# Maxima of two gathered tiles a stage ahead, and a reordered start of the first attention layer

## The chip, the cores and the metric

The kernel runs on one core of one Trainium2 chip. The metric is the device time of one execution in microseconds; of several runs the median is given.

## The reference

Eight graphs (B = 8) of N = 1024 nodes with C = 128 features go through four residual layers with a layer norm and a ReLU in front of each. All graphs go through all layers independently of one another.

```python
h = jnp.maximum(_layernorm(x), 0.0); x = x + L0(adj, h)   # max over <= 25 gathered neighbours, then a linear layer, ReLU
h = jnp.maximum(_layernorm(x), 0.0); x = x + L1(h, adj)   # additive attention, relu logits, ELU
h = jnp.maximum(_layernorm(x), 0.0); x = x + L2(h, adj)   # additive attention, leaky-relu logits
h = jnp.maximum(_layernorm(x), 0.0); x = x + L3(h, adj)   # 8-head dot-product attention, out projection
# L0: feats = X[idx]  (S = 25 lowest-numbered neighbours); agg = feats.max(axis=2); relu([X, agg] @ W + b)
# L1: e = relu(f_src[:, :, None] + f_dst[:, None, :]); att = softmax(where(adj > 0, e, -9e15)); elu(att @ h)
# L3: masked scores are -inf, so a row without neighbours becomes NaN; in L1 and L2 it attends evenly
```

## The kernel before

**Pipeline.** Work goes in stages, one for each graph g. In stage g the dense layers L1, L2 and L3 of graph g run; beside them L0 of the next graph a = g + 1 (gather, maximum, linear layer), and for graph n = g + 2 the layer norm of its input and the neighbour lists. Each engine has its own hand-written order (`stages` of VectorE, ScalarE and TensorE, `both` of SyncE and GpSimd); `beside(...)` calls a step of graph a, `ahead(...)` one of graph n. Engines meet only through counting semaphores, and each executes strictly in its order, so a wait in front of one step holds up everything behind it on that engine.

**Gather and maxima.** GpSimd does nothing but gather: for each of the T = 8 tiles of 128 nodes it issues 25 indirect DMAs (L438, `gather`), each fetching one neighbour row for 128 nodes into `rows[:, t % 2]`. There are two such buffers; tile t may be gathered only when `rows_used` says that the maxima of tile t - 2 have been taken. VectorE takes them with `reduce_rows(g, t)`, five instructions (L642 to L656, `fold_rows` parts 0, 1, 2). TensorE then transposes the result (`agg_T`) and multiplies (`agg_out`, L1415 to L1417; L1417 adds the bias b), and VectorE adds the residual (`finish_rows`, L666). In stage g the maxima of graph a are taken at these places: tile 0 at the end of the stage before (`ahead(reduce_rows, 0)`); tiles 1 and 2 in pieces between the logits of L1 (`beside_first`); tile 3 after L1's output; tile 4 after L2's; tiles 5, 6, 7 between the maxima of L3's heads. The neighbour lists of graph n are made in ten pieces for each of four pairs of tiles; the last pair (`lists(3, ...)`) is finished after `normalise`, at the stage's end.

**L1 and L2.** `add_rows` writes the node term into two PSUM banks (L1473). `add_max` lets VectorE run over eight tiles (L731) and a short chain (L738 to L750) to a shift for each row, split into three bf16 parts `c3`; `c_rows` transposes it on TensorE (L1501), `add_row` copies it (L755). Then `add_logits` makes eight logit tiles (L765) in turns with `add_attend` on TensorE: bias and mask into PSUM (L1545, L1547), and the weighted sums of the exponentials (L1519, `weigh`). `mask_T` transposes the eight adjacency tiles (L1445) and ScalarE copies them (L1092). A row without neighbours gets even weights: its indicator row `erow` times the column sums `colsum` (L1494) is added in `empty_sums` (L1528), since all of its exponentials are zero.

**End of a stage.** `project` on TensorE transposes the heads' sums (L1656), puts the bias bo into PSUM (L1661), transposes the attention output (L1667), and multiplies with Wo (L1674); VectorE's `last_residual` (L887) adds x and the NaN column and writes `xo`, which SyncE stores. Then `add_max` of the next stage follows on VectorE.

## Time and profile before

| | us |
|---|---|
| median of 3 runs (2828.23 to 2852.01) | 2833.89 |
| the profiled execution, whole | 2841.72 |
| its span, first to last instruction | 2839.9 |

| engine | busy us | share of span |
|---|---|---|
| TensorE, matmuls | 2097.6 | 74% |
| VectorE | 1992.7 | 70% |
| GpSimd (gather) | 1570.1 | 55% |
| ScalarE | 1218.1 | 43% |

No engine is busy throughout; the shares are averages over stages whose parts have different limits. In the rows below, PE is TensorE (PEld its weight loads), DVE VectorE, ACT ScalarE, POOL GpSimd, SP SyncE; L642 is line 642 of the kernel. A bracket at the end of a row gives how long the engine stood idle before it and what ended that.

### The profile page before, as it was taken

Reading aid. Unit: us, or ns where it says so; the run is one execution under the profiler, and the core shown is the slowest. Engines: PE = TensorE matmul, PEld = TensorE weight load, DVE = VectorE, ACT = ScalarE, POOL = GpSimd, SP = SyncE. Lnnn points to the kernel's source line nnn. Section 1 sums busy time; section 2 is a strip of 40 time slices with the busy share of each in tenths; the row PEclk is TensorE's granted clock in tenths of the full one; section 3 lists DMA queues with packets and bytes.
Section 4 is the critical chain, followed back from the end, with each engine's and each line's share of the span. In section 5 each row is a group of like instructions: output and inputs, shape, how many; then the busy total and the mean of one; then the engine's idle time right before and its main releaser. Section 6 shows DMA issues by size and latency. Waiting matters only on the chain.

```text
span 2839.9 us, 41155 instructions
## 1 busy us (share of the span) xinstructions
PE 2097.6 (74%) x12074; PEld 1056.1 (37%) x12074; DVE 1992.7 (70%) x6129; ACT 1218.1 (43%) x1489; POOL 1570.1 (55%) x1608
## 2 busy tenths in 40 slices
PE   2111456899679877998679867997789867997798
PEld 1100334235423454336423444325523443335323
DVE  8433447887688867886688868887788757745563
ACT  3200223366326723474326723474336622573254
POOL 4777777664767457654767457655766376300000
PEclk9999877799769977898769977899779876997799
DMA  5556337733574437623674437633683347310100
GB/s 166 116 64 50 82 58 90 94 87 84 73 102 70 108 50 103 89 83 75 74 100 70 107 53 105 89 83 79 73 112 73 61 46 94 37 53 1 26 20 8
DMA packets 121937, 213.59 MB, mean 75 GB/s; under 512 B 41508, under 2 KB 67240, under 8 KB 121704
## 3 DMA queue, kind: packets, MB, share of 16 engines
q0 software_dynamic: 51200, 104.96, 34.7%
q1 hardware_dynamic: 59752, 70.77, 8.0%
q10 hardware_dynamic: 10752, 35.13, 3.7%
q8 instruction: 100, 1.64, 0.2%
q14 instruction: 133, 1.09, 0.1%
HBM read 176.75 MB, written 8.39 MB: 65 GB/s over the span
## 4 chain that ended last, share of the span: by engine, by line
PE 46%; issue 17%; POOL 16%; DVE 11%; ACT 6%; DMA 4%; ACTq 1%; DVEq 0%; POOLq 0%; SPq 0%
POOL rows L438 16%; PE ps L1635 8%; PE ps L1622 7%; PE ps L1624 7%; PE ps L1598 7%; PE ps L1519 5%; DVE junk L842 3%; ACT U L1187 3%; PE ps L1545 2%; PE ps L1584 2%; DMA rows<-hscr,idx 2%; PE ps L1547 1%; ACT U L1173 1%; DMA U<-parts 1%; PE ps L1562 1%
## 5 line engine op out<-in xcount | busy, mean ns | idle before, releaser
L438 POOL DMA_INDIRECT rows<-hscr,idx x1600 | 1568.9, 981 | 871.8 <-issue 708.0
L1187 ACT ACTIVATE U<-ps 128x1024 f32<-128x1024 f32 x512 | 521.6, 1024 | 354.8 <-PE ps L1624 343.4
L850 DVE CUSTOM_DVE_ANT_0 junk<-ps,mb 128x512 bf16<-128x512 f32 x768 | 511.2, 691 | 145.0 <-PE ps L1598 138.9
L1622 PE MATMUL ps<-U 99*128 99x512 bf16 x1024 | 396.8, 387 | 18.0 <-ACT U L1173 15.8
L1624 PE MATMUL ps<-mT,identbig 128*128 128x512 fp8e4 x1024 | 395.1, 386 | 0.0
L1598 PE MATMUL ps<-U 96*128 96x512 bf16 x768 | 298.5, 391 | 13.5 <-DVE mxp L850 5.5
L1635 PE MATMUL ps<-U,vaug 128*17 128x512 f32 x2048 | 270.0, 598 | 36.3 <-ACT U L1187 35.6
L1519 PEld LDWEIGHTS ps<-haug,U 128*128 128x128 f32 x2048 | 276.2, 209 | 3.7
L1519 PE MATMUL ps<-haug,U 128*128 128x131 f32 x2048 | 276.6, 294 | 0.0
L642 DVE TENSOR_TENSOR rows<-rows 128x1536 f32<-128x1536 f32 x64 | 112.3, 1754 | 224.2 <-DMA rows<-hscr,idx 224.2
L765 DVE SCALAR_TENSOR_TENSOR U<-U,dcs,ps 128x1024 f32<-128x1024 f32 x128 | 163.1, 1277 | 106.1 <-PE ps L1547 90.5
L1409 PE MATMUL ps<-ident,agg 128*128 128x128 f32 x64 | 20.4, 319 | 245.9 <-DVE xA L666 215.4
L1584 PE MATMUL ps<-U 96*128 96x512 bf16 x256 | 129.7, 622 | 79.8 <-DMA U<-parts 55.6
L1598 PEld LDWEIGHTS ps<-U 96*128 96x128 bf16 x768 | 74.6, 97 | 287.4 <-DVE mxp L850 231.4
L842 DVE CUSTOM_DVE_ANT_0 junk<-ps,mb 128x1024 bf16<-128x1024 f32 x128 | 151.7, 1222 | 36.9 <-PE ps L1584 32.3
L1622 PEld LDWEIGHTS ps<-U 99*128 99x128 bf16 x1024 | 100.8, 98 | 198.1 <-issue 82.1
L731 DVE CUSTOM_DVE_ANT_0 junk<-ps,mb 128x1024 bf16<-128x1024 f32 x128 | 148.9, 1219 | 20.8 <-PE ps L1473 17.6
L1131 ACT ACTIVATE U<-U,dcs 128x1024 f32<-128x1024 f32 x64 | 73.5, 1148 | 194.5 <-DVE U L765 194.4
L1173 ACT ACTIVATE U<-ps 3x1024 bf16<-3x1024 bf16 x64 | 64.7, 1012 | 213.8 <-PE ps L1607 212.5
L1131 ACT ACTIVATE U<-U 128x1024 f32<-128x1024 f32 x64 | 67.6, 1057 | 201.8 <-DVE U L765 201.6
L1068 ACT ACTIVATE aggT<-ps 128x128 f32<-128x128 f32 x64 | 17.6, 275 | 301.8 <-PE ps L1409 269.5
L1463 PE MATMUL ps<-ident,outT 128*128 128x128 f32 x192 | 43.9, 403 | 134.6 <-DVE outT L709 130.7
(181 smaller groups left out, 3099.6 us busy)
## 6 DMA issues: line engine op xcount, KB each, us to landing
adjk<-in_adj SPq DMA_DIRECT2D x64, 512.0 KB, 5.8
adjm<-in_adj ACTq DMA_DIRECT2D x64, 512.0 KB
rows<-hscr,idx POOLq DMA_INDIRECT x1600
U<-parts SPq DMA_DIRECT2D x720, 32.0 KB
x<-in_x SPq DMA_DIRECT2D x8, 512.0 KB, 7.8
hscr<-hA SPq DMA_DIRECT2D x8, 512.0 KB, 3.4
out_x<-U SPq DMA_DIRECT2D x8, 512.0 KB, 4.0
U<-parts ACTq DMA_DIRECT2D x48, 32.0 KB
```

What stands on the lines that cost most here:

```text
L438: pool.indirect_dma_start(out=rows[:, t % 2, k * C:(k + 1) * C], out_offset=None, in_=hscr[par][:, :], in_offset=bass.IndirectOffsetOnAxis ...
L731: V.tensor_tensor_reduce(out=junk[:, t % 2, :], in0=banks(MXB), in1=mb[:, t, :], scale=1.0, scalar=-HUGE, op0=ALU.add, op1=ALU.max, accum_ ...
L765: V.scalar_tensor_tensor(out=Z[:, jt % 2, :], in0=NS, scalar=dcs[:, 0, jt:jt + 1], in1=banks(2 * (jt % 2)), op0=ALU.max, op1=ALU.add).then ...
L842: V.tensor_tensor_reduce(out=junk[:, v % 2, :], in0=banks(2 * (v % 2)), in1=mb[:, t, :], scale=1.0, scalar=-HUGE, op0=ALU.add, op1=ALU.max ...
L850: V.tensor_tensor_reduce(out=junk[:, 0, n * HALF:(n + 1) * HALF], in0=ps[:, MXB + n, :], in1=mb[:, t, n * HALF:(n + 1) * HALF], scale=1.0, ...
L1187: A.activation(PT3[:, n % 2, 2 * m:2 * m + 2, :], ps[:, 2 * m:2 * m + 2, :], ACT.Exp).then_inc(p_ready.sem, 1)
L1519: last = M(o, PT[:, jt, t * P:(t + 1) * P], haug[:, jt, :], start=False, stop=(jt == T - 1 and t == t1 - 1))
L1584: last = M(ps[:, 2 * (v % 2) + n, :], stackq[0:KQ, h, t * P:(t + 1) * P], stackk[0:KQ, h, n * HALF:(n + 1) * HALF], start=True, stop=True)
L1598: M(ps[:, MXB + n, :], stackq[0:KQ, h, t * P:(t + 1) * P], stackk[0:KQ, h, n * HALF:(n + 1) * HALF], start=True, stop=True).then_inc(mx_fu ...
L1622: M(o, stackk[0:KS, h, k * P:(k + 1) * P], stackq[0:KS, h, ih * HALF:(ih + 1) * HALF], start=True, stop=False)
L1624: last = M(o, identbig[:, :], mT[:, k, ih * HALF:(ih + 1) * HALF], start=False, stop=True)
L1635: last = M(ps[32 * c:32 * c + VW, OUTB, :], vaug[:, k, grp * GH + c // 2, :], PT3[:, n % 2, c, :], start=(k == 0), stop=(k == T - 1), tile ...
```

## The change

1. The maxima of tile 1 of graph n are taken at the end of the stage before (`ahead(reduce_rows, 1)`), behind `normalise`; in exchange the last pieces of `lists(3, ...)` go into the next stage, between L1's logits. Tile 1's pieces vanish from `beside_first` except in the first stage; the last piece of tile 2 moves inside it.
2. `last_residual` goes from the stage's end to behind the first logits of the next stage; the store follows it (`store_last`). `xo` moves to another quarter of `U2`.
3. `add_rows(0)` and the mask transposes 2 and 3 go ahead of the out projection (`out_project`); the mask transposes alternate between two PSUM banks (`mbank`). `trans_hA`, `agg_T(0)`, `agg_out(0)` go behind the bias of the first logits, and `c_rows` waits for fewer steps.
4. In L1 an empty row is made even by adding 2^100 to its source term (`bigb` x `erowb` in `add_sources`), which cancels the mask's -2^100; `colsum` and `empty_sums` stay in L2 only.
5. The biases b and bo, before one row in f32, are three bf16 rows (`brow3`), prepared once.
6. `junk`, the unread output of the maxima, is laid into other tiles.

```diff
@@ -164,10 +165,12 @@
...
 mT = sb("mT", [P, T, N], FP8)
-junk = sb("junk", [P, 2, N], BF16)
+junk = sb("junk", [P, N], BF16)
 ecol = sb("ecol", [P, T], BF16)
...
 erow = sb("erow", [1, N])
+erowb = sb("erowb", [1, N], BF16)
+bigb = sb("bigb", [1, P], BF16)
 lnB = sb("lnB", [P, T, 12])
...
@@ -191,8 +194,10 @@
...
 attT = U2[:, N:2 * N]
-xo = U2[:, 2 * N:3 * N].rearrange("p (t c) -> p t c", t=T)
+xo = U2[:, 3 * N:4 * N].rearrange("p (t c) -> p t c", t=T)
 parts = sb("parts", [P, 2, 3, N], BF16)
+junk_add = parts[:, 0, 0:2, :]
+junk_first = U2[:, 0:N].bitcast(BF16).rearrange("p (b n) -> p b n", b=2)
 vaug = sb("vaug", [P, T, H, VW])
...
@@ -209,6 +214,14 @@
...
     return ps[:, b, :].bitcast(BF16)
+
+def zbank(l, jt):
+
+    return 2 * ((jt + 1 - l) % 2)
+
+def mbank(jt):
+
+    return (ABANK, OUTB)[jt % 2]
...
@@ -376,6 +391,10 @@
...
+    def store_last(g):
+        sp.wait_ge(xo_ready.sem, xo_ready.before(g, 1))
+        sp.dma_start(out[g - 1, :, :].rearrange("(t p) c -> p t c", p=P), xo).then_inc(o_stored.sem, 16)
+
     def store(g):
...
@@ -401,16 +420,21 @@
...
             load_x(n, par, g)
-            for t in range(T - 2):
+            load_adj(n, 0)
+            load_adj(n, 1)
+        if not_first(g):
+            store_last(g)
+        if n is not None:
+            for t in range(2, T - 2):
                 load_adj(n, t)
...
                 load_adj(n, t)
-        store(g)
     graphs(sp, first, both)
+    store(B - 1)
     sp.wait_ge(o_stored.sem, 16 * B)
...
@@ -762,8 +795,10 @@
...
                 dve.wait_ge(pt_ready.sem, pt_ready.of(g, n - 1))
+            elif n == 0 and not_first(g):
+                dve.wait_ge(y3_full.sem, y3_full.before(g, 1))
             V.scalar_tensor_tensor(out=Z[:, jt % 2, :], in0=NS, scalar=dcs[:, 0, jt:jt + 1],
-                                   in1=banks(2 * (jt % 2)), op0=ALU.max, op1=ALU.add).then_inc(z_ready.sem, 1)
+                                   in1=banks(zbank(l, jt)), op0=ALU.max, op1=ALU.add).then_inc(z_ready.sem, 1)
             beside_tile(jt)
...
@@ -780,6 +815,8 @@
...
             dve.wait_ge(x_taken.sem, x_taken.of(g, 1))
+            if not_first(g):
+                dve.wait_ge(o_stored.sem, o_stored.before(g, 16))
             for t0, t1, pv in pvs:
...
@@ -881,8 +918,8 @@
...
-    def last_residual(g):
-        dve.wait_ge(y3_full.sem, y3_full.of(g, 1))
+    def last_residual(done):
+        dve.wait_ge(y3_full.sem, done)
         for t in range(T):
...
@@ -900,20 +937,33 @@
...
             if jt == 0:
+                if not_first(g):
+                    last_residual(y3_full.before(g, 1))
+                empties_nan(g)
+            elif jt == 1:
+                if is_first(g):
+                    beside(fold_rows, 1, 0)
                 ahead(stats_A, par)
-            elif jt in (1, 2):
-                beside(fold_rows, 1, jt - 1)
-                if jt == 2:
-                    beside(finish_rows, 0, 1 - par)
+            elif jt == 2:
+                if is_first(g):
+                    beside(fold_rows, 1, 1)
+                else:
+                    beside(lists, 3, 1 - par, ROUNDS + 2, ROUNDS + 4)
+                beside(finish_rows, 0, 1 - par)
             elif jt == 3:
-                beside(fold_rows, 1, 2)
+                if is_first(g):
+                    beside(fold_rows, 1, 2)
+                else:
+                    beside(lists, 3, 1 - par, ROUNDS + 4)
                 ahead(scales_A)
...
             elif jt == 5:
+                beside(fold_rows, 2, 1)
+            elif jt == 6:
                 ahead(make_key, 0, ABANK)
-            elif jt == 6:
-                beside(fold_rows, 2, 1)
+            else:
+                beside(fold_rows, 2, 2)
...
@@ -924,11 +974,9 @@
...
         add_row(g, 0)
-        empties_nan(g)
         if is_first(g):
...
         add_logits(g, 0, beside_first)
-        beside(fold_rows, 2, 2)
         ahead(make_key, 1, ABANK)
...
@@ -967,8 +1015,9 @@
...
         normalise(g)
-        ahead(lists, 3, par, ROUNDS + 2)
-        last_residual(g)
+        ahead(reduce_rows, 1)
+        if a is None:
+            last_residual(y3_full.of(g, 1))
...
@@ -1034,7 +1083,8 @@
...
         act.wait_ge(erow_full.sem, erow_full.of(g, 1))
-        A.activation(erow[:, :], bankb(ABANK)[0:1, :], ACT.Copy).then_inc(erow_ready.sem, 1)
+        A.activation(erow[:, :], bankb(ABANK)[0:1, :], ACT.Copy)
+        A.activation(erowb[:, :], bankb(ABANK)[0:1, :], ACT.Copy).then_inc(erow_ready.sem, 1)
...
@@ -1116,12 +1166,10 @@
...
         act.wait_ge(ns_full.sem, ns_full.of(g, l + 1))
-        if l == 0:
-            if not_first(g):
-                act.wait_ge(o_stored.sem, o_stored.before(g, 16))
-        A.activation(NS, banks(0), ACT.Copy).then_inc(ns_ready.sem, 1)
-        act.wait_ge(cs_full.sem, cs_full.of(g, l + 1))
-        A.activation(colsum[:, :], ps[0:1, OUTB, CS:CS + AW], ACT.Copy).then_inc(cs_ready.sem, 1)
+        A.activation(NS, banks(0 if l else 2), ACT.Copy).then_inc(ns_ready.sem, 1)
+        if l == 1:
+            act.wait_ge(cs_full.sem, cs_full.of(g, 1))
+            A.activation(colsum[:, :], ps[0:1, OUTB, CS:CS + AW], ACT.Copy).then_inc(cs_ready.sem, 1)
...
@@ -1231,15 +1281,16 @@
...
         mask_T(g, 2)
+        mask_T(g, 3)
         add_evac(g, 0)
-        mask_T(g, 3)
+        mask_T(g, 4)
+        mask_T(g, 5)
         add_rows_evac(g, 0)
-        for t in range(EARLY, T):
-            mask_T(g, t)
+        mask_T(g, 6)
+        mask_T(g, 7)
         beside(evac_hA)
...
             beside(evac_agg, 0)
-        take_x(g)
         add_exp(g, 0, bits_first)
...
@@ -1414,7 +1468,7 @@
...
         M(o, aggT[:, :], w0[:, 1, :], start=False, stop=False)
-        M(o, ones[0:1, :], b0r[:, :], start=False, stop=True).then_inc(l0_full.sem, 1)
+        M(o, ones3[:, 0:P], brow3[:, 0, :], start=False, stop=True).then_inc(l0_full.sem, 1)
...
@@ -1435,15 +1489,15 @@
...
             pe.wait_ge(erow_ready.sem, erow_ready.of(g, 1))
-        elif jt < EARLY:
-            pe.wait_ge(mT_made.sem, mT_made.of(g, jt))
-        elif jt == EARLY:
-            pe.wait_ge(ns_ready.sem, ns_ready.of(g, 1))
-        elif jt >= EARLY + 2:
+        elif jt == 1:
+            if not_first(g):
+                pe.wait_ge(out_evac.sem, out_evac.before(g, NG))
+        else:
             pe.wait_ge(mT_made.sem, mT_made.of(g, jt - 1))
+            if jt == 5:
+                pe.wait_ge(proj_act.sem, proj_act.of(g, 1))
         for t in range(T):
-            last = pe.transpose(bankb(ABANK if jt < EARLY else jt % 2)[:, t * P:(t + 1) * P], mb[:, t, jt * P:(jt + 1) * P],
-                                identb[:, :])
+            last = pe.transpose(bankb(mbank(jt))[:, t * P:(t + 1) * P], mb[:, t, jt * P:(jt + 1) * P], identb[:, :])
         last.then_inc(mT_full.sem, 1)
...
@@ -1474,6 +1528,8 @@
...
     def add_proj(g, l):
+        if l == 0:
+            pe.wait_ge(mT_made.sem, mT_made.of(g, 4))
         for n, (t0, t1) in enumerate(ADD_TILES):
...
@@ -1481,15 +1537,18 @@
...
     def add_sources(g, l):
-        if l == 0 and not_first(g):
-            pe.wait_ge(xo_ready.sem, xo_ready.before(g, 1))
+        if l == 0:
+            pe.wait_ge(proj_act.sem, proj_act.of(g, 1))
         for n in range(2):
-            last = M(ps[:, n, :], wsrc[l][:, :], hT[:, n * HALF:(n + 1) * HALF], start=True, stop=True)
+            half = slice(n * HALF, (n + 1) * HALF)
+            last = M(ps[:, (0 if l else 2) + n, :], wsrc[l][:, :], hT[:, half], start=True, stop=(l == 1))
+            if l == 0:
+                last = M(ps[:, 2 + n, :], bigb[:, :], erowb[:, half], start=False, stop=True)
         last.then_inc(ns_full.sem, 1)
-    def add_colsum(g, l):
-
-        pe.wait_ge(proj_act.sem, proj_act.of(g, l + 1))
+    def add_colsum(g):
+
+        pe.wait_ge(proj_act.sem, proj_act.of(g, 2))
         for jt in range(T):
...
@@ -1529,24 +1588,32 @@
...
         if l == 0:
-            pe.wait_ge(mT_made.sem, mT_made.of(g, T))
+            pe.wait_ge(mT_made.sem, mT_made.of(g, 2))
         apart(pe)
         masks(0)
-        masks(1)
-        pe.wait_ge(cs_ready.sem, cs_ready.of(g, l + 1))
-        empty_sums(0)
-        beside_tile(-1)
+        if l == 1:
+            masks(1)
+            pe.wait_ge(cs_ready.sem, cs_ready.of(g, 1))
+            empty_sums(0)
+            beside_tile(-1)
         c_rows(g, l)
...
                 pe.wait_ge(z_ready.sem, z_ready.of(g, l * T + jt - 1))
+            elif l == 0 and jt == 1:
+                beside_tile(-1)
+                pe.wait_ge(mT_made.sem, mT_made.of(g, T))
+                if not_first(g):
+                    pe.wait_ge(xo_ready.sem, xo_ready.before(g, 1))
+                apart(pe)
+                masks(1)
             for n in range(2):
...
@@ -1658,7 +1725,7 @@
...
                 for n in range(2):
-                    M(ps[:, n, :], ones[0:1, :], bor[:, :].rearrange("p (a c) -> p a c", a=1).broadcast_to([1, 4, C]),
+                    M(ps[:, n, :], ones3[:, 0:P], brow3[:, 1:2, :].broadcast_to([3, 4, C]),
                       start=True, stop=False)
...
@@ -1687,27 +1754,30 @@
...
             mask_T(g, 1)
-        add_rows(g, 0)
-        mask_T(g, 2)
+            add_rows(g, 0)
+            mask_T(g, 2)
+            mask_T(g, 3)
         add_proj(g, 0)
-        mask_T(g, 3)
+        mask_T(g, 4)
+        mask_T(g, 5)
         add_sources(g, 0)
-        add_colsum(g, 0)
-        for t in range(EARLY, T):
-            mask_T(g, t)
-        beside(trans_hA)
-        if not_first(g):
-            beside(agg_T, 0)
+        mask_T(g, 6)
+        mask_T(g, 7)
...
                 beside(agg_out, 0)
-            elif jt == -1 and not (q == 0 and is_first(g)):
-                beside(agg_out, 2 * q)
-            if jt == 2:
+            elif jt == -1:
+                if q == 0:
+                    beside(trans_hA)
+                if q == 0 and not_first(g):
+                    beside(agg_T, 0)
+                if q == 1 or not_first(g):
+                    beside(agg_out, 2 * q)
+            if jt == 3 - q:
                 ahead(word_T_beside, 2 * q, a, 2 * q + 1)
-            if jt == 4:
+            if jt == 5 - q:
                 ahead(words, 2 * q, ABANK)
...
@@ -1756,14 +1826,13 @@
...
         attend(g, NG - 1, turns)
-        def next_graph(step):
-            if step == 0:
-                beside(mask_T, 0)
-            if step == 2:
-                beside(trans_x, 0)
-                beside(mask_T, 1)
-
-        project(g, next_graph)
+        project(g, lambda half: beside(mask_T, 0) if half == 0 else None)
+        beside(trans_x, 0)
+        beside(mask_T, 1)
+        beside(add_rows, 0)
+        beside(mask_T, 2)
+        beside(mask_T, 3)
+        out_project(g)
```

## Rows read from the trace of the kernel before

**Rows 1.** Windows, two stages: us, busy PE PEld DVE ACT POOL, PEclk, DMA, GB/s

```profile
976.26:1292.66 316.40, 259.37 (x1508) 130.42 (x1506) 248.17 (x762) 150.72 (x185) 193.37 (x200) 0.84 0.50 84
2548.98:2834.11 285.13, 237.70 (x1284) 111.13 (x1282) 158.83 (x426) 116.17 (x131) 0.00 (x0) 0.86 0.06 14
```

**Rows 2.** Timeline of VectorE (start us, us): tile 3's maxima in three stages

```profile
736.55 1.76 DVE L642 TENSOR_TENSOR rows<-rows 128x1536 f32<-128x1536 f32 x1 [13.15 <-DMA rows<-hscr,idx]
...
1051.50 1.76 DVE L642 TENSOR_TENSOR rows<-rows 128x1536 f32<-128x1536 f32 x1 [13.06 <-DMA rows<-hscr,idx]
...
2312.85 1.76 DVE L642 TENSOR_TENSOR rows<-rows 128x1536 f32<-128x1536 f32 x1 [12.96 <-DMA rows<-hscr,idx]
```

**Rows 3.** Timeline of GpSimd: tile 1's last issue, tile 3's first and last

```profile
933.46 0.99 POOL L438 DMA_INDIRECT rows<-hscr,idx  x1 [0.30 <-issue]
...
1012.39 0.94 POOL L438 DMA_INDIRECT rows<-hscr,idx  x1 [28.19 <-issue]
...
1044.71 0.94 POOL L438 DMA_INDIRECT rows<-hscr,idx  x1 [0.30 <-issue]
```

**Rows 4.** Timeline of VectorE from one stage's end into the next stage

```profile
969.59 0.47 DVE L564 MAX8 vals<-key 128x8 f32<-128x128 f32 x2
...
976.26 2.16 DVE L887 SCALAR_TENSOR_TENSOR U<-ps,nancol,xB 128x128 f32<-128x128 f32 x8 [4.14 <-PE ps L1674]
978.33 1.21 DVE L731 CUSTOM_DVE_ANT_0 junk<-ps,mb 128x1024 bf16<-128x1024 f32 x1
...
997.00 0.68 DVE L755 COPY c3row<-ps 3x1024 bf16<-3x1024 bf16 x1 [7.52 <-PE ps L1501]
...
998.90 1.28 DVE L765 SCALAR_TENSOR_TENSOR U<-U,dcs,ps 128x1024 f32<-128x1024 f32 x1 [0.94 <-PE ps L1545]
...
1001.65 1.26 DVE L765 SCALAR_TENSOR_TENSOR U<-U,dcs,ps 128x1024 f32<-128x1024 f32 x1
...
1011.37 0.29 DVE L656 TENSOR_TENSOR agg<-rows 128x128 f32<-128x128 f32 x1
...
1107.90 1.75 DVE L642 TENSOR_TENSOR rows<-rows 128x1536 f32<-128x1536 f32 x1
```

**Rows 5.** Timeline of TensorE over both attention layers of one stage

```profile
968.39 1.98 PE L1661 MATMUL ps<-bor,ones 1*128 1x512 f32 x4
...
987.44 0.61 PE L1398 MATMUL ps<-ident,hA 128*128 128x128 f32 x4
...
990.65 0.33 PE L1409 MATMUL ps<-ident,agg 128*128 128x128 f32 x1 [0.69 <-ACT hTA L1062]
...
995.95 1.01 PE L1501 MATMUL ps<-identb,c 128*3 128x128 bf16 x8
...
999.42 2.39 PE L1528 MATMUL ps<-colsum,erow 1*128 1x131 f32 x10
...
1028.09 0.27 PE L1409 MATMUL ps<-ident,agg 128*128 128x128 f32 x1
...
1029.37 0.48 PE L1417 MATMUL ps<-b0r,ones 1*128 1x128 f32 x2
...
1040.35 2.88 PE L1473 MATMUL ps<-outT,wdst 128*128 128x512 f32 x4
...
1055.97 0.45 PE L1409 MATMUL ps<-ident,agg 128*128 128x128 f32 x1 [7.35 <-DVE xA L666]
...
1074.88 3.70 PE L1519 MATMUL ps<-haug,U 128*128 128x131 f32 x16
...
1089.57 0.38 PE L1545 MATMUL ps<-c3row,onesb 3*128 3x512 bf16 x1
...
1090.11 1.95 PE L1519 MATMUL ps<-haug,U 128*128 128x131 f32 x16
```

**Rows 6.** Windows, two stretches of the second attention layer; columns as in rows 1

```profile
1056.00:1076.00 20.00, 13.63 (x49) 8.64 (x50) 16.98 (x42) 4.29 (x6) 15.12 (x17) 0.50 0.51 49
1080.00:1096.00 16.00, 16.00 (x121) 12.34 (x121) 12.53 (x40) 8.85 (x11) 12.04 (x14) 1.00 0.58 119
```

58 lines of the change are left out of this document (37 added, 21 removed).

## Prediction

> **What bounds the kernel.** I read the windows by stage first. A whole stage takes 316.4 us, and in it no engine is full: TensorE 259, VectorE 248, GpSimd 193; the last stage, which has no gather, no lists and no maxima beside it, takes 285.1 [rows 1]. So a stage is a chain of waits across engines, and the reader should look for its largest single holes. The chain of waits names one in each stage: GpSimd idle, then its 25 issues, the landing, then VectorE's maxima. The timelines show the same. VectorE stands 13.06 us in front of tile 3's maxima (from 1038.44 to 1051.50) because the rows have not landed; this recurs in the six stages that have a gather beside them and are not the first, 76.6 us in all, 13.15 in the first of them and 12.96 in the last [rows 2]. The gather is late by order, not by rate: GpSimd stood 28.19 us before tile 3's first issue at 1012.39 [rows 3], and that issue comes just behind the end of tile 1's maxima at 1011.66, which frees the buffer [rows 4]. From first issue to the maxima it is 39.1 us (1012.39 to 1051.50).
>
> The second hole is the start of the first attention layer. VectorE's chain to the row shifts ends at 989.48 (997.00 less 7.52), but TensorE reaches their transposition only at 995.95 [rows 4, 5]: it is 6.5 us behind, with mask transposes, column sums, `trans_hA`, `empty_sums` and `agg_out` queued in front of it.
>
> **Tile 1's maxima ahead.** They move behind `normalise`, into the place of the last list pieces (969.59 to 972.12; VectorE then idles 4.14 us until the out projection ends) [rows 4]. They cost about 4.1 us: tile 3's, from 1051.50 to TensorE's release at 1055.97, took 4.4 with `finish_rows` [rows 2, 5]. The cover is that idle time and the displaced 2.5 us of lists; without it, 4.1 us would stand on the path. They need tile 1's rows: its last issue ends at 934.45 and landing takes 6.8 us (1044.71 to 1051.50) [rows 2, 3], so about 941.2, 28 us early.
>
> Tile 3's gather can then start right behind tile 2's, at 984.2 (1012.39 less 28.19), and is usable 39.1 us later, at 1023.3 [rows 2, 3]. VectorE wants it at 1038.4, or up to 9 us sooner if the first layer gains what is worked out below: slack 6 to 15 us. What is late next? Behind the maxima and `finish_rows` stands the second layer's `add_max`, which also needs `add_rows`, ending at 1043.23 [rows 5]. VectorE would be free at 1038.44 + 4.4 = 1042.9. So it goes on at 1043.3 in place of 1056.0: 12.7 of the 13.06 us are kept. Over six stages 76.6 - 6 x 0.36 = 74.5 us.
>
> The wait could reappear a tile on. Tile 4's gather waits for tile 2's maxima, now the last piece between the logits, by 1024 even without any gain (before TensorE's `agg_T` at 1028.09); 39 us later is 1063, and tile 4's maxima are due at 1107.90, or some 20 us earlier [rows 4, 5]. That leaves 25 us. Tiles 5 to 7 follow VectorE's own order, which shifts with everything else. The lists of tiles 6 and 7, later by a layer's start, are needed only behind that.
>
> **The start of the first layer.** Gains: the 6.5 us that TensorE is behind, as column sums, first `empty_sums` and `trans_hA` to `agg_out` leave the queue ahead of `c_rows`; and 2.2 us, as `add_max` at 978.33 no longer stands behind `last_residual` (2.16) [rows 4]. Together 8.7 us until the first logits. Losses: what left the queue now stands between first and second logits, which were 2.75 us apart (998.90 to 1001.65) [rows 4]. `trans_hA` with its copies to the end of `agg_T` took 3.5 us (987.44 to 990.98), `agg_out` 1.5 more (1028.09 to 1029.85, without `agg_T`), then four bf16 matmuls of 0.38 us, about 1.5 [rows 5]: 6.8 with the handover, so 4.0 lost. `last_residual`, on which the second logits wait too, hides in these. On VectorE 4.1 us of maxima leave the layer, 2.5 of lists and 2.2 of residual enter, and on TensorE the second `empty_sums` (2.39) leaves [rows 4, 5]: about even, less 1 to 2 us because the first key is now made behind the seventh logits, and TensorE's next word transposition waits for that key. Net I take 3 us a stage; bounds 0, if the inserted steps eat it all, and 8.7, if they hide. Six stages give 18. The last stage has none of the inserted steps: I take 5 of 8.7.
>
> **Cheaper biases.** L1661 took 1.98 us; two bf16 matmuls of the same width take 0.76 [rows 5]. The half of `normalise` that runs beside it covers part: 0.7 us a stage. L1417 took 0.48; a quarter of 0.38 replaces it: 0.3 to 0.4 for each tile, on the path in the four tiles inside the heads' loop at most. I take half of that. For about seven stages 8 us in all (bounds 0 and 12). SyncE's store moves past two adjacency loads and now follows the first logits; what overwrites `xo` is the layer's output `y`, written behind all eight logits, some 30 us on (998.90 to 1029.85) [rows 4, 5], so the store has that long; if it took longer, `add_out` would wait. New copies of biases are made in the prelude, which waits for gathers: nothing. The second small copy of the empty row on ScalarE and the relocated junk: nothing, being under the heads' tail.
>
> **Sum.** 74.5 + 18 + 5 + 8 = 105.5 us. Against the profiled execution's own 2841.72 us this gives 2736; the median of the runs is 7.8 us lower, so 2833.9 - 105.5 = **2728 us**.
>
> **Rivals.**
> *The clock stays up as well.* In the second layer TensorE idles 7.35 us, then runs at a granted clock of 0.50, the 1.2 GHz level, from 1056 to 1076, and at 1.00 from 1080 [rows 5, 6]. A weighting turn costs 3.70 us at the one and 1.95 at the other [rows 5]. With tile 3 on time that idle goes; one or two turns at full clock return 1.75 to 3.5 us a stage, 10 to 21 in six: about 2710. Against: VectorE paces these turns as well, and TensorE may still idle at the layer norm before. The Trainium skill, "TensorE: Matmul & The Clock Gate", section "What's actually happening", says that the slow state is the default and that activity releases it. By that rule this rival would hold, and it does agree with the drop behind the idle time here.
>
> *The first layer turns into the bound.* The inserted chain, the residual, the lists and the later key could cost not 3 us less but 7 more a stage, if all three (4.0, 2.2, about 1) add up with nothing of the 8.7 kept. Then 74.5 + 8 - 42 = 40 us: 2793. Against: the 6.5 us are plain queueing ahead of `c_rows`.
>
> *The wait returns at another tile.* If the landing takes 15 us longer in the busier stretch, or VectorE comes that early, tile 3 or 4 is late again and only the 31 us of the other terms remain: 2803, or nearer to no change. Against: the slack of 6 to 25 us.
>
> *Slower than before.* VectorE, at the stage's end, stands in front of tile 1's maxima because its rows are late; behind it `add_max` and with it the whole next layer waits. The slack is 28 us [rows 3, 4]. It decides from there: each further microsecond costs six, and to be over 1% slower (28 us) tile 1 must be late by 28 + (105 + 28) / 6 = 50 us. Time then 2862 or more. Tile 1 is issued right behind tile 0, so only a gather well below its rate does this.
>
> **Chances.** The forecast 0.66 (own range 2705 to 2760), the clock rival 0.16, the first layer 0.06, the returning wait 0.08 (half of it within 1%), slower 0.04. The range takes in the first two and their bounds: below, 74.5 + 6 x 6 + 8 + 12 + 21 = 152, so 2682, rounded out to 2675; above, 74.5 with a small loss in the first layer, 2770, rounded to 2775. It leaves out 0.18. 1% is about what a measurement of this kernel can tell from no change; faster by more 0.92, within 0.04, slower 0.04.
>
> **What would show it.** Right: no VectorE wait for rows at L642 outside the first stage; GpSimd's idle before tile 3 under 1 us; stages of about 295 to 300 us; first logits 8 us nearer to the heads' end, and second logits 6 to 7 us behind the first. Wrong: a VectorE wait for rows at tile 1, 3 or 4; first-layer turns longer than now; or the second layer's `c_rows` late on TensorE, which would put the saved 12.7 us back into its queue.

## The result and the profile after

The changed kernel takes 2743.9 us (median of 4 runs, 2740.45 to 2753.43) where the kernel before takes 2838.75 in the same comparison (4 runs, 2828.23 to 2852.01). The ratio is 0.9665, with a 95% interval of 0.9638 to 0.9691: 95 us, or 3.4%, less. The forecast was 2728, with a range of 2675 to 2775. The profiled execution is the longest of the four, 2753.43 us with a span of 2751.3.

A whole stage and the last stage of the changed kernel, by windows, followed by two stretches behind the end of the first attention layer (busy time of each engine, then the granted clock of TensorE, DMA share, GB/s). They answer to [rows 1] and [rows 6]:

```profile
957.00:1257.26 300.26, 251.44 (x1472) 122.35 (x1470) 248.53 (x763) 151.71 (x187) 196.46 (x201) 0.86 0.54 89
2453.98:2737.52 283.54, 233.02 (x1278) 106.60 (x1276) 159.19 (x426) 121.66 (x142) 0.00 (x0) 0.86 0.06 14
1012.00:1028.00 16.00, 6.64 (x27) 4.39 (x26) 13.81 (x46) 4.18 (x8) 12.65 (x12) 0.61 0.19 46
1040.00:1052.00 12.00, 10.86 (x47) 7.98 (x48) 9.15 (x25) 5.93 (x8) 9.26 (x10) 0.50 0.86 101
```

The windows of [rows 1] run from one residual to the next, these from one normalisation to the next. Taken that way before too, the stage lost 17.8 us (318.07, from 967.06 to 1285.13, to 300.26) and the last one 1.7 (285.26 to 283.54). VectorE's work is unchanged (248), so what went is waiting.

GpSimd's timeline in the same stage, against [rows 3]; tile 2's first issue, the change from tile 2 to tile 3 (the 25th and 26th issue) and from tile 3 to tile 4:

```profile
942.99 0.94 POOL L462 DMA_INDIRECT rows<-hscr,idx  x1 [18.80 <-DVE agg L689]
...
973.96 0.94 POOL L462 DMA_INDIRECT rows<-hscr,idx  x1 [0.30 <-issue]
975.21 0.94 POOL L462 DMA_INDIRECT rows<-hscr,idx  x1 [0.30 <-issue]
...
1006.89 0.94 POOL L462 DMA_INDIRECT rows<-hscr,idx  x1 [0.30 <-issue]
1010.00 0.94 POOL L462 DMA_INDIRECT rows<-hscr,idx  x1 [2.17 <-issue]
```

The 28.19 us ahead of tile 3 are gone. Its last issue starts at 1006.89; [rows 2, 3] have 6.8 us from that start to usable rows (1044.71 to 1051.50), so its rows are there at about 1013.7.

VectorE in the same stage, against [rows 2, 4]: normalisation, tile 1's maxima (L675 to L689), the logits maxima of the first layer, its shift rows, its first two logits with the residual between them, then tile 3's maxima and the second layer's logits maxima:

```profile
957.00 0.36 DVE L911 RECIPROCAL rdh<-ps 128x32 f32<-128x32 f32 x1 [1.13 <-PE ps L1723]
959.52 1.75 DVE L675 TENSOR_TENSOR rows<-rows 128x1536 f32<-128x1536 f32 x1
...
963.35 0.29 DVE L689 TENSOR_TENSOR agg<-rows 128x128 f32<-128x128 f32 x1
964.66 1.22 DVE L764 CUSTOM_DVE_ANT_0 parts<-ps,mb 128x1024 bf16<-128x1024 f32 x1 [1.02 <-PE ps L1527]
...
975.71 0.18 DVE L783 TENSOR_TENSOR c<-csc,c 128x8 bf16<-128x8 f32 x1
976.59 0.68 DVE L788 COPY c3row<-ps 3x1024 bf16<-3x1024 bf16 x1 [0.70 <-PE ps L1560]
978.03 1.28 DVE L800 SCALAR_TENSOR_TENSOR U<-U,dcs,ps 128x1024 f32<-128x1024 f32 x1 [0.76 <-PE ps L1612]
979.23 2.15 DVE L924 SCALAR_TENSOR_TENSOR U<-ps,nancol,xB 128x128 f32<-128x128 f32 x8
...
985.56 1.28 DVE L800 SCALAR_TENSOR_TENSOR U<-U,dcs,ps 128x1024 f32<-128x1024 f32 x1 [3.66 <-PE ps L1612]
...
1023.05 1.75 DVE L675 TENSOR_TENSOR rows<-rows 128x1536 f32<-128x1536 f32 x1
...
1028.98 1.23 DVE L764 CUSTOM_DVE_ANT_0 parts<-ps,mb 128x1024 bf16<-128x1024 f32 x1 [1.61 <-PE ps L1527]
```

Neither tile 1's nor tile 3's maxima carry a bracket: nothing is waited for. Tile 3's are asked for at 1023.05, 9.4 us behind the landing estimated above. The shift rows follow their chain at once (0.70 us, where it was 7.52), and the residual runs in the gap between the first and second logits.

TensorE beside it, against [rows 5]: the first layer's row matmuls, the out projection behind them, transposition of the shift rows, first logits, the steps that now stand behind these, and then the second layer:

```profile
962.53 1.98 PE L1527 MATMUL ps<-outT,wdst 128*128 128x512 f32 x4 [0.28 <-ACT outT L1157]
...
965.25 2.00 PE L1742 MATMUL ps<-wT,U 128*128 128x128 f32 x16
...
975.95 0.61 PE L1560 MATMUL ps<-identb,c 128*3 128x128 bf16 x8 [0.56 <-DVE c L783]
977.33 0.60 PE L1612 MATMUL ps<-c3row,onesb 3*128 3x512 bf16 x2 [0.78 <-DVE c3row L788]
977.86 0.90 PE L1452 MATMUL ps<-ident,hA 128*128 128x128 f32 x4
...
983.24 0.28 PE L1471 MATMUL ps<-brow,ones 3*128 3x128 bf16 x1
...
1023.28 1.94 PE L1517 MATMUL ps<-ident,outT 128*128 128x128 f32 x8 [8.99 <-DVE outT L742]
1025.06 3.78 PE L1527 MATMUL ps<-outT,wdst 128*128 128x512 f32 x4
...
1040.37 1.01 PE L1560 MATMUL ps<-identb,c 128*3 128x128 bf16 x8 [3.05 <-DVE c L783]
...
1048.06 3.70 PE L1578 MATMUL ps<-haug,U 128*128 128x131 f32 x16
```

The same matmuls (L1527) take 1.98 us in the first layer and 3.78 in the second, where TensorE had idled 8.99 us ahead of them.

To see where the 95 us lie, each stage can be cut at landmarks that both timelines have. The table has means over the six middle stages (the second to the seventh), in us, worked out from the timelines of the profiled executions, one for each kernel; the kernels of the experiments stand in it too. A stage starts with VectorE's first L911 row; the logits are VectorE's L800 rows, the end of a layer is the end of TensorE's last weighted sums (L1578), and the head scores are TensorE's L1651 (line numbers of the changed kernel).

| kernel | normalise to 1st logits | 1st to 2nd logits | to end of 1st layer | to 1st logits of 2nd layer | to end of 2nd layer | to first head scores | to next normalise | stage |
|---|---|---|---|---|---|---|---|---|
| before | 30.39 | 3.12 | 26.32 | 41.58 | 28.55 | 24.43 | 159.45 | 313.85 |
| changed | 22.40 | 7.38 | 26.69 | 30.12 | 29.02 | 24.41 | 159.16 | 299.18 |
| e1 | 22.65 | 7.26 | 26.95 | 39.72 | 28.13 | 24.28 | 158.63 | 307.62 |
| e2 | 30.20 | 3.12 | 25.85 | 29.92 | 28.80 | 24.30 | 159.24 | 301.42 |
| e3 | 27.19 | 7.52 | 26.01 | 29.90 | 28.89 | 24.15 | 158.93 | 302.60 |
| e4 | 21.69 | 7.23 | 26.93 | 28.71 | 28.53 | 23.15 | 158.92 | 295.17 |
| e5 | 22.18 | 7.38 | 26.39 | 30.28 | 28.95 | 24.34 | 159.89 | 299.41 |
| e6 | 22.36 | 5.55 | 28.28 | 30.14 | 28.75 | 24.23 | 158.82 | 298.12 |
| e7 | 23.43 | 6.87 | 26.68 | 30.34 | 29.08 | 24.39 | 158.91 | 299.70 |
| e8 | 21.86 | 7.26 | 27.01 | 28.40 | 28.50 | 22.97 | 159.57 | 295.55 |
| e9 | 27.49 | 5.53 | 26.74 | 30.15 | 28.74 | 24.18 | 159.15 | 301.98 |
| e10 | 21.83 | 5.60 | 27.90 | 28.42 | 28.67 | 23.04 | 159.19 | 294.65 |

Two columns moved: the way to the second layer's first logits (11.46 us a stage) and the start of the first layer (7.99 less, 4.26 more). One of the six stages, the one from 1257 us, starts slowly in the changed kernel (29.21 us to the first logits, 20.98 to 21.10 in the others), which the last section tells of; it lifts the mean of that column by 1.4 us there.

### The profile page after: what moved, and what is told of

Read it like the earlier page. It is cut to its first block, busy times and chain, and to the rows that moved or that the text cites. A ratio compares the mean times of both kernels' runs of the same rounds, so it can differ in the third digit from the quotient of the medians.

```text
span 2751.3 us, 40534 instructions
## 1 busy us (share of the span) xinstructions
PE 2036.8 (74%) x11756; PEld 994.2 (36%) x11756; DVE 1997.8 (73%) x6135; ACT 1219.0 (44%) x1489; POOL 1572.7 (57%) x1608
## 3 DMA queue, kind: packets, MB, share of 16 engines
q8 instruction: 98, 1.61, 0.2%
## 4 chain that ended last, share of the span: by engine, by line
PE 52%; DVE 14%; issue 12%; POOL 9%; ACT 8%; DMA 2%; ACTq 1%; DVEq 0%; SPq 0%; POOLq 0%
POOL rows L462 9%; PE ps L1702 8%; PE ps L1578 8%; PE ps L1689 7%; PE ps L1665 7%; PE ps L1691 7%; PE ps L1612 3%; ACT U L1235 3%; DVE U L879 3%; PE ps L1614 2%; PE ps L1651 2%; DVE parts L764 1%; PE ps L1527 1%; ACT U L1221 1%; PE ps L1517 1%
## 5 line engine op out<-in xcount | busy, mean ns | idle before, releaser
L1578 PEld LDWEIGHTS ps<-haug,U 128*128 128x128 f32 x2048 | 279.9, 212 | 3.7
L1578 PE MATMUL ps<-haug,U 128*128 128x131 f32 x2048 | 281.0, 297 | 0.0
L800 DVE SCALAR_TENSOR_TENSOR U<-U,dcs,ps 128x1024 f32<-128x1024 f32 x128 | 163.4, 1278 | 128.8 <-PE ps L1614 90.3
L675 DVE TENSOR_TENSOR rows<-rows 128x1536 f32<-128x1536 f32 x64 | 112.1, 1752 | 152.7 <-DMA rows<-hscr,idx 152.7
L1651 PE MATMUL ps<-U 96*128 96x512 bf16 x256 | 129.7, 623 | 79.4 <-DMA U<-parts 55.2
L764 DVE CUSTOM_DVE_ANT_0 parts<-ps,mb 128x1024 bf16<-128x1024 f32 x128 | 149.1, 1221 | 40.3 <-PE ps L1527 28.5
L879 DVE CUSTOM_DVE_ANT_0 U<-ps,mb 128x1024 bf16<-128x1024 f32 x128 | 151.7, 1223 | 33.4 <-PE ps L1651 28.8
L1221 ACT ACTIVATE U<-ps 3x1024 bf16<-3x1024 bf16 x64 | 64.7, 1012 | 210.0 <-PE ps L1674 208.7
L1691 PEld LDWEIGHTS ps<-mT,identbig 128*128 128x128 bf16 x1024 | 101.8, 99 | 92.1 <-issue 6.7
```

The costliest lines, as they stand in the source:

```text
L764: V.tensor_tensor_reduce(out=junk_add[:, t % 2, :], in0=banks(MXB), in1=mb[:, t, :], scale=1.0, scalar=-HUGE, op0=ALU.add, op1=ALU.max, ac ...
L800: V.scalar_tensor_tensor(out=Z[:, jt % 2, :], in0=NS, scalar=dcs[:, 0, jt:jt + 1], in1=banks(zbank(l, jt)), op0=ALU.max, op1=ALU.add).then ...
L879: V.tensor_tensor_reduce(out=junk_first[:, v % 2, :], in0=banks(2 * (v % 2)), in1=mb[:, t, :], scale=1.0, scalar=-HUGE, op0=ALU.add, op1=A ...
L1578: last = M(o, PT[:, jt, t * P:(t + 1) * P], haug[:, jt, :], start=(l == 0 and jt == 0 and t == t0), stop=(jt == T - 1 and t == t1 - 1))
L1651: last = M(ps[:, 2 * (v % 2) + n, :], stackq[0:KQ, h, t * P:(t + 1) * P], stackk[0:KQ, h, n * HALF:(n + 1) * HALF], start=True, stop=True)
L1691: last = M(o, identbig[:, :], mT[:, k, ih * HALF:(ih + 1) * HALF], start=False, stop=True)
```

## The experiments

All ten against the kernel before, which ran beside them. "Against the changed kernel" is the difference of the two ratios times 2838.75 us. Each ratio is known to about 0.3%, so such a difference alone says nothing under some 11 us; there the timelines decide.

| kernel | median us | ratio (95% interval) | against the changed kernel, us |
|---|---|---|---|
| changed | 2743.90 | 0.9665 (0.9638 to 0.9691) | |
| e1 tile 1 back | 2803.15 | 0.9887 (0.9850 to 0.9925) | +63 |
| e2 tile 1 alone | 2768.77 | 0.9777 (0.9735 to 0.9819) | +32 |
| e3 residual back | 2775.05 | 0.9784 (0.9747 to 0.9822) | +34 |
| e4 keep busy | 2721.63 | 0.9602 (0.9564 to 0.9640) | -18 |
| e5 float32 biases | 2753.00 | 0.9693 (0.9668 to 0.9717) | +8 |
| e6 aggregation later | 2735.53 | 0.9630 (0.9605 to 0.9656) | -10 |
| e7 projection first | 2753.49 | 0.9695 (0.9664 to 0.9725) | +9 |
| e8 keep busy more | 2717.82 | 0.9562 (0.9533 to 0.9592) | -29 |
| e9 aggregation ahead | 2763.55 | 0.9707 (0.9679 to 0.9735) | +12 |
| e10 later and busy | 2715.41 | 0.9543 (0.9516 to 0.9569) | -35 |

### Tile 1's maxima back in the first layer (e1)

```diff
                     elif jt == 1:
-                        if is_first(g):
-                            beside(fold_rows, 1, 0)
+                        beside(fold_rows, 1, 0)
                     elif jt == 2:
-                        if is_first(g):
-                            beside(fold_rows, 1, 1)
-                        else:
-                            beside(lists, 3, 1 - par, ROUNDS + 2, ROUNDS + 4)
+                        beside(fold_rows, 1, 1)
                     ...
-                ahead(reduce_rows, 1)
+                ahead(lists, 3, par, ROUNDS + 2)
```

> The changed kernel with one part undone: tile 1's maxima are taken between the first layer's logits again and the last list pieces at the stage's end. Theory (the gather's order is the largest term): tile 3's rows are late again in six stages, VectorE waits 11 to 14 us at each, and the time rises by 65 to 80 us from 2744, to 2810 to 2825. Rival (the start of the first layer carries the gain and the exchange of maxima and lists is incidental): under 25 us more, at most 2770.

It measured 2803.15 us, and the wait for tile 3 is back in all six stages, 10.29 to 12.96 us each and 65.7 together. VectorE's timeline:

```profile
1039.69 1.76 DVE L675 TENSOR_TENSOR rows<-rows 128x1536 f32<-128x1536 f32 x1 [10.46 <-DMA rows<-hscr,idx]
```

The column to the second layer's first logits rises by 9.60 us a stage, 58 in all, which is the loss within its error; the whole stage is 8.44 longer, as the second layer and the heads are a little shorter. So the wait is what tile 1's move takes away. It is 10.5 here and not the 13.1 of [rows 2], because VectorE asks for tile 3 later, 28.5 us behind the end of tile 1's maxima (before 26.8), and the rows are usable 0.9 us sooner behind that end.

### Tile 1's maxima ahead, alone (e2)

The kernel before with that move and nothing else:

```diff
-                    elif jt in (1, 2):
-                        beside(fold_rows, 1, jt - 1)
+                    elif jt == 1:
+                        if is_first(g):
+                            beside(fold_rows, 1, 0)
                     ...
-                ahead(lists, 3, par, ROUNDS + 2)
+                ahead(reduce_rows, 1)
```

> The kernel before with only this part of the change: tile 1's maxima behind the normalisation, the last list pieces between the next first layer's logits. Theory: the six waits for tile 3 go and nothing else does, 68 to 76 us less than 2839, so 2763 to 2771. Rival (what is saved is lost in TensorE's queue ahead of the shift rows, or on VectorE in the first layer, unless the other parts come too): 2800 or more.

It measured 2768.77 us, 63 by the ratio and 70 by the medians under the kernel before, and its column to the second layer is that of the changed kernel (29.92 against 30.12). By the ratios e2 brings 63 us and all the rest alone (e1) 32, together 95, which is what the whole change brings. Each is known to some 11 us, so that the parts add is shown only to that; in the single profiled executions the stages of e2 and e1 are 12.4 and 6.2 us shorter than before, and those of the changed kernel 14.7.

### The residual back at the stage's end (e3)

```diff
                     if jt == 0:
-                        if not_first(g):
-                            last_residual(y3_full.before(g, 1))
                         empties_nan(g)
                     ...
-                if a is None:
-                    last_residual(y3_full.of(g, 1))
+                last_residual(y3_full.of(g, 1))
```

> The changed kernel with the last residual at the stage's end again, ahead of the first layer's maxima on VectorE. The prediction's step: 2.2 us a stage in seven stages, 15 us more than 2744. Rival one (the trace of the changed kernel: the maxima start at 964.7, before the out projection ends at 967.2, so a residual in front of them holds them back until 969.4): 4.7 us a stage, 33 us more. Rival two (TensorE's queue hides it): under 5 us more.

It measured 2775.05 us, 31 to 34 more than the changed kernel, about 5 a stage; that is the first rival's size, not the prediction's 2.2. VectorE's timeline shows why: the residual and the start of the logits maxima behind it.

```profile
966.54 0.29 DVE L689 TENSOR_TENSOR agg<-rows 128x128 f32<-128x128 f32 x1
970.49 2.16 DVE L924 SCALAR_TENSOR_TENSOR U<-ps,nancol,xB 128x128 f32<-128x128 f32 x8 [3.66 <-PE ps L1739]
972.57 1.21 DVE L764 CUSTOM_DVE_ANT_0 parts<-ps,mb 128x1024 bf16<-128x1024 f32 x1
```

From normalisation (960.20 there) to these maxima it takes 12.4 us, in the changed kernel 7.7. Of the residual's place not only its 2.16 us stand in the way but also its wait for the out projection, 3.66. The changed kernel waits 1.02 for the row matmuls instead: 2.16 + 3.66 - 1.02 = 4.8 us a stage, which is what the table's first column has (27.19 against 22.40). The whole stage is less far apart in the two profiled executions, 3.4 us, or 4.1 without the slow stage at 1257 us.

### Unused matmuls where TensorE idled (e4)

The changed kernel with 32 matmuls of no use to the result ahead of the second layer's transposes and 26 ahead of the third's, in a bank that is free there:

```diff
+                keep_busy(z_ready.of(g, T), 32)
                 trans_x(g, 1)
                 ...
+                keep_busy(z_ready.of(g, 2 * T), 26)
                 trans_x(g, 2)
```

> The changed kernel with unused matmuls added on TensorE where it idles: 32 ahead of the transposes of the second layer's input and 26 ahead of those of the third, each of 512 columns into a free PSUM bank (about 0.22 us each at the full clock, so 7.0 and 5.7 us of a gap of 9.0 and 7.2 us); their results are overwritten unread. Theory one (a TensorE at its 1.2 GHz level is on the path there: row products 3.8 us in place of 1.9, transposes 1.9 in place of 1.1, a weighting turn 3.7 in place of 2.0, queries 3.8 in place of 2.0): the granted clock stays at 1.00 over both gaps, and 4 to 7 us a stage come back, 2690 to 2712. Theory two (VectorE paces these stretches): the clock rises, but the time stays within 8 us of 2744. Theory three (the added matmuls stand in the way): 2750 or more.

It measured 2721.63 us, 18 (by ratios) to 22 (by medians) under the changed kernel. Windows, then TensorE's timeline (its first row is the unused matmuls) and a row of VectorE's, the first of the second layer's logits maxima; this stage runs 6 us ahead of the changed kernel's:

```profile
1012.00:1028.00 16.00, 13.81 (x76) 7.89 (x74) 15.31 (x45) 5.46 (x12) 12.48 (x12) 1.00 0.25 46
1028.00:1040.00 12.00, 7.26 (x31) 4.28 (x32) 9.23 (x27) 2.52 (x3) 9.19 (x10) 0.60 0.81 41
...
1008.21 7.08 PE L1507 MATMUL ps<-mT,identbig 128*128 128x512 fp8e4 x32
1017.27 1.10 PE L1523 MATMUL ps<-ident,outT 128*128 128x128 f32 x8 [1.98 <-DVE outT L742]
1018.58 1.98 PE L1533 MATMUL ps<-outT,wdst 128*128 128x512 f32 x4 [0.21 <-ACT outT L1157]
...
1032.71 1.01 PE L1566 MATMUL ps<-identb,c 128*3 128x128 bf16 x8 [3.97 <-DVE c L783]
...
1040.40 3.70 PE L1584 MATMUL ps<-haug,U 128*128 128x131 f32 x16
...
1021.28 1.21 DVE L764 CUSTOM_DVE_ANT_0 parts<-ps,mb 128x1024 bf16<-128x1024 f32 x1
```

With TensorE occupied the granted clock is 1.00 from 1012 to 1028 and not 0.61, and the transposes with the row matmuls take 3.1 us and not 5.7. The Trainium skill ("TensorE: Matmul & The Clock Gate", section "What's actually happening") holds the slow clock to be the default and activity what releases it; this run agrees. VectorE's maxima no longer wait for the row matmuls (1.61 us in the changed kernel). The table puts the gain on the three columns from the end of the first layer to the first head scores: 1.41, 0.49 and 1.26 us a stage, 19 in all. That lies between theories one and two. TensorE idles again, for 3.97 us, in front of the end of VectorE's maxima and the chain behind them (from 1021.28 to 1032.66), and falls to the lower level; the weighted sums at 1040.40 take 3.70 us, as in the changed kernel.

### Biases in float32 again (e5)

```diff
-                M(o, ones3[:, 0:P], brow3[:, 0, :], start=False, stop=True).then_inc(l0_full.sem, 1)
+                M(o, ones[0:1, :], browf[:, 0, :], start=False, stop=True).then_inc(l0_full.sem, 1)
                 ...
-                            M(ps[:, n, :], ones3[:, 0:P], brow3[:, 1:2, :].broadcast_to([3, 4, C]),
+                            M(ps[:, n, :], ones[0:1, :], browf[:, 1:2, :].broadcast_to([1, 4, C]),
```

> The changed kernel with its two bias matmuls (the aggregation's and the out projection's) back in float32 from one row, by two more loads ahead of the first stage; nothing else differs. Prediction's step (c): the bias in three bfloat16 rows is worth 8 us in all, so this kernel should be at about 2752 us where the changed one was at 2744. Rival, from the segments of the two traces (first head scores to the next normalisation 159.7 us before and after, second layer's logits 0.5 us longer after): TensorE does not set the end in the stretches where the bias stands, and this kernel is within 3 us of the changed one (2741 to 2747).

It measured 2753.00 us, 8 to 9 more, as the prediction's step has it; the time alone would not separate that from nothing. The timelines do in part: the heads' part is 0.73 us a stage longer than in the changed kernel (159.89 against 159.16), and normalisation to first logits 0.5 us in four of the six stages (21.5 against 21.0; 22.75 against 21.10 in the first of them, and the slow stage at 1257 us not counted). Whole stages are 1.04 us longer without that slow stage, about 6 us over six, but only 0.23 with it. The aggregation's bias on TensorE in this kernel (0.48 us, in the changed one 0.23):

```profile
1014.66 0.48 PE L1473 MATMUL ps<-browf,ones 1*128 1x128 f32 x2
```

What hid this gain from the two first traces is that with equal biases the changed kernel's heads are 0.4 us a stage longer than those of before (159.89 in e5, 159.45 before). What adds that isn't identified.

### The first tile's aggregation behind the second logits (e6)

```diff
-                    if jt == 1 and q == 0 and is_first(g):
-                        beside(agg_T, 0)
-                        beside(agg_out, 0)
+                    if jt == 1 and q == 0:
+                        if is_first(g):
+                            beside(agg_T, 0)
+                        beside(agg_out, 0)
                     ...
-                        if q == 1 or not_first(g):
+                        if q == 1:
                             beside(agg_out, 2 * q)
```

> The changed kernel with the first tile's aggregation matmuls (four at 0.6 to 0.8 us and their transposes' wait) moved on TensorE from between the shift rows and the logits of the first layer's tile 1 to behind these logits, in every stage and not in the first alone; nothing else differs. Theory one: they stand between VectorE's first and second logits maximum, which lie 7.3 us apart in the changed kernel and 2.75 before; with them out of the way that gap falls by 2 us or more a stage, 12 us in all: about 2732 us. Rival: what comes behind (the residual of the last stage, 2.15 us, and the maxima, on VectorE) fills the gap anyway, and the time is within 3 us of the changed kernel's 2744.

It measured 2735.53 us, 8 to 10 less, with intervals that overlap. The gap it aimed at falls by 1.83 us a stage, as theory one says, and the following stretch of the same layer grows by 1.59. Within the layer 0.3 us a stage is left, 2 us in all. So the rival holds for the layer, and the section on e9 shows what stops the gap at 5.55 us; the rest of the difference lies in stretches that the edit doesn't touch, and isn't claimed for it.

### The out projection ahead again (e7)

```diff
+                out_project(g)
                 beside(add_rows, 0)
                 beside(mask_T, 2)
                 beside(mask_T, 3)
-                out_project(g)
```

> The changed kernel with one order on TensorE put back: at the end of a stage the out projection of the last graph goes again ahead of the first layer's row matmuls and the mask transposes of tiles 2 and 3. Nothing else differs. By the prediction's step (b), in which the place in TensorE's queue was worth 6.5 us a stage and the residual's place on VectorE 2.2, this kernel loses up to 6.5 us a stage: 2744 + 6 x 6.5 = 2783 us. By the measurement of the residual put back (31 us of the 20 net that the start gained) the queue is worth little by itself: 2 us a stage, about 2757 us. Rival: nothing at all (2741 to 2747), since the first logits wait for VectorE's normalisation and not for TensorE's queue.

It measured 2753.49 us, 9 more, with overlapping intervals, nearest to the second expectation's time; the timelines show normalisation to first logits longer by 1.2 to 1.3 us in every middle stage but the one from 1256 us, and the gap behind it 0.5 shorter. This place in the queue is worth under 1 us a stage, and nothing like 6.5.

### The aggregation ahead of the shift rows (e9)

```diff
                     empty_sums(0)
-                    beside_tile(-1)
+                beside_tile(-1)
                 c_rows(g, l)
                 ...
                     elif l == 0 and jt == 1:
-                        beside_tile(-1)
```

> The changed kernel with one order on TensorE put back: the transposes of the next graph's input, its first tile's transpose and its aggregation matmuls stand again ahead of the transposes of the shift rows (c_rows) in the first attention layer, not behind the first logits. Nothing else differs. By the prediction's step (b) their place costs 6.5 us a stage ahead of the first logits and gives back 4.0 between the first and the second logits, 2.5 net: 2744 + 6 x 2.5 = 2759 us, with normalisation to first logits at 27.5 us and first to second logits at 3.3. Rival one: the first layer is paced by the sum of both gaps, so the place is worth nothing: 2741 to 2747 us. Rival two: the residual, which fills the wait behind the first logits in the changed kernel, then stands in the way too, and the loss is 6 us a stage: 2780 us.

It measured 2763.55 us: 12 more by the ratios, and 2.8 more a stage in the profile (301.98 against 299.18). First logits are 5.1 us later, the second follow 1.85 sooner. TensorE's and VectorE's timelines:

```profile
978.54 0.61 PE L1560 MATMUL ps<-identb,c 128*3 128x128 bf16 x8
...
984.36 1.01 PE L1570 MATMUL ps<-mT,identbig 128*128 128x512 fp8e4 x2 [3.56 <-issue]
...
979.19 0.68 DVE L788 COPY c3row<-ps 3x1024 bf16<-3x1024 bf16 x1 [4.63 <-PE ps L1560]
980.90 1.28 DVE L800 SCALAR_TENSOR_TENSOR U<-U,dcs,ps 128x1024 f32<-128x1024 f32 x1 [1.03 <-PE ps L1611]
982.10 2.15 DVE L924 SCALAR_TENSOR_TENSOR U<-ps,nancol,xB 128x128 f32<-128x128 f32 x8
...
986.44 1.28 DVE L800 SCALAR_TENSOR_TENSOR U<-U,dcs,ps 128x1024 f32<-128x1024 f32 x1 [1.42 <-PE ps L1611]
```

VectorE's chain had ended at 974.56, and TensorE came 4.0 us later: the queue of the prediction, by itself. It is 4.0 and not 6.5; column sums and empty sums, which stood in that queue too, stay out of it here. Of the expected times the prediction's (2.5 net, 2759 us) is nearest, and its 27.5 us to the first logits came, but not its 3.3 us from first to second. That gap is 5.53, because the mask matmuls of the second logits must wait for the residual, which now stands alone there: the residual ends at 984.25 and they start at 984.36, an idle time that the profile puts down to "issue". So rival two is right that the residual stands in the way, and wrong in the size.

Three kernels together give the price of that gap: 7.38 us with aggregation and residual (the changed kernel), 7.52 with the aggregation alone (e3), 5.53 with the residual alone (e9), and 1.94 with neither (the last stage of e3). The two hide behind each other, so taking away the aggregation alone, as in e6, can give back no more than 1.85.

### More unused matmuls (e8) and both gains together (e10)

```diff
                 apart(pe)
+                if l == 1:
+                    for _ in range(13):
+                        M(ps[:, 3, :], identbig[:, :], mT[:, 0, 0:HALF], start=True, stop=True)
                 masks(0)
```

> The kernel of the unused matmuls (2721.6 us) with 13 more of them, ahead of the second layer's masks, where TensorE had nothing to do for 3.97 us ahead of the shift rows and its granted clock stood at 0.50 for the following 12 us (weighted sums of a tile 3.70 us and not 1.96). Theory one: TensorE at the lower clock sets the end there, and with the clock kept the stretch loses 3 us a stage, 18 in all: about 2704 us. Rival: VectorE's logits maxima set the end of that stretch, and the time is within 5 us of 2721.6, whatever the clock does.

It measured 2717.82 us, 4 under e4 by the medians and 11 by the ratios, with overlapping intervals. But the clock wasn't kept. TensorE's timeline, then windows:

```profile
1026.08 2.97 PE L1601 MATMUL ps<-mT,identbig 128*128 128x512 fp8e4 x13
...
1032.72 0.73 PE L1566 MATMUL ps<-identb,c 128*3 128x128 bf16 x8 [1.14 <-DVE c L783]
1034.22 1.88 PE L1621 MATMUL ps<-c3row,onesb 3*128 3x512 bf16 x4 [0.77 <-DVE c3row L788]
...
1040.12 3.51 PE L1584 MATMUL ps<-haug,U 128*128 128x131 f32 x16
...
1032.00:1036.00 4.00, 2.51 (x13) 1.29 (x14) 1.92 (x5) 0.00 (x0) 3.08 (x4) 0.63 0.80 35
1036.00:1040.00 4.00, 4.00 (x15) 2.50 (x14) 4.00 (x11) 2.79 (x3) 3.02 (x4) 0.50 0.99 42
```

Two short idles of TensorE (1.14 and 0.77 us) stand where the clock falls to the lower level. So the two theories aren't told apart: what the second layer would do at full clock stays open.

The last kernel joins e6 and e8:

> Both gains in one kernel: the first tile's aggregation matmuls behind the logits of tile 1 in every stage (2735.5 us alone) and the 71 unused matmuls of the second layer and of its ends (2717.8 us alone), against the changed kernel's 2744. If the two work in different stretches (first layer; end of the first to end of the second layer) they add: 2744 - 8.5 - 26 = 2709 us. Rival: the earlier end of the first layer only lengthens VectorE's wait for the gathered rows of tile 3, which had little left to spare, and the time stays at 2716 to 2719 us.

It measured 2715.41 us, 2 less than e8 by the medians and 5 by the ratios. Against the changed kernel that is 28 us by the medians, and 35 by the ratios, where the sum asked for 34.5; with some 11 us of error the runs don't tell sum and rival apart. There is no wait for gathered rows outside the first stage and the prelude, so the rival's mechanism isn't what happens. As in e6 the first gap shrinks (7.26 to 5.60) and the rest of that layer grows (27.01 to 27.90). Its ratio is the lowest of all, 0.9543, with an interval that overlaps that of e8.

## Why the prediction was right, step by step

**The stall of tile 3.** Forecast 74.5 us; the column to the second layer's first logits gained 11.46 a stage, 69 in all, and e1 and e2 put it at 58 to 70. The mechanism held in each part: tile 3's gather right behind tile 2's (expected from 984.2 with normalisation at 967.06, so 17.1 us behind that; it came at 975.21, 18.2 behind), VectorE later than the landing by 9.4 us (slack forecast 6 to 15). What was mis-sized is the next wait. The prediction kept all but 0.36 us, with `add_rows` at the 2.88 us of [rows 5]; it took 3.78, at a granted clock of 0.50 (the 1.2 GHz level; e4 has 1.98 at 1.00), and VectorE waits 1.61 for it.

**The start of the first layer.** Forecast net 18 us over six stages: 8.7 gained and 4.0 lost a stage, 1 to 2 for the key and VectorE's load. Measured 7.99 gained, 4.26 lost, and 0.37 more to the layer's end: 3.36 net, 20 in all. The sum was right, its parts weren't, so that it came out is partly luck. The queue ahead of `c_rows` was given 6.5 and the residual 2.2. Undone one at a time the aggregation's place is worth 5.1 us to the first logits, the residual's 4.8 and the out projection's 1.2; these overlap, as they add up to more than 8. That the residual hides in the inserted steps was right (7.38 us with it, 7.52 without), though the gap came a little longer than the 6 to 7 forecast. The residual was under-sized because the prediction counted its duration and used its wait of 4.14 us [rows 4] as cover for tile 1's maxima; e3 shows that most of that wait remains beside the maxima and is lifted only by the residual's move. The key's wait came as forecast, 1.0 us on TensorE. The last stage gained 3.5 of the 5 in its first layer, and 1.7 as a whole.

**Biases.** Forecast 8 us, though its own terms, 0.7 and 0.6 to 0.8 us a stage over seven, add up to 9 or 10. The time of e5 gives 8 to 9, which its error doesn't tell from nothing, and its timelines about 6. Comparing the two traces alone would have put it near nothing.

**The sum.** 105.5 forecast, 95 measured. The two profiled executions, by which the columns are read, lie only 88 us apart, since the changed kernel's is 9.5 us above its median; so the missing 10 us can be divided only roughly. By the columns the stall returned about 6 us less than forecast and the last stage 3 less, the start 2 more, and the stretch ahead of the first middle stage is 2 us longer. The rest is work that the prediction held for free: the second layer from its first logits to its end is 0.47 us a stage longer, and the heads by 0.44 with equal biases, some 5 us over six stages. What adds these two stays open.

**The rivals.** The clock rival's condition did not come true: TensorE still idles 8.99 us at the layer norm, the granted clock is still low behind it (0.61, then 0.50), and the second layer's first weighted sums still take 3.70 us. Only this first turn is slow, before and after (the next takes 1.96 us in both), so one turn a stage and not two could have come back. The price stays untested. When e4 fills that idle and the one ahead of the third layer the time falls by 18 to 22, near the 10 to 21 that the rival had, but from other rows: transposes and row matmuls got faster, and the turn that the rival counted on takes 3.70 us there too. The first layer did not turn into the bound, no tile's wait returned, and tile 1's maxima found their rows landed.

## What to carry to other kernels

A double-buffered gather is freed by the last use of its buffer, so look for a consumer that stands late in its engine's order though its data landed long ago: here moving one tile's maxima a stage ahead was worth 63 to 70 us of 2839. A step that waits must be priced with its wait, not with its duration (2.16 us against 4.8 here), and moving it into a gap that other work fills anyway took both off the path (7.52 us without it, 7.38 with it). Two gaps of one layer can trade against each other, as in e6 and e9, so sum a layer's segments and don't read one gap alone.
